# Recommendation tower on one core: nine instead of seven tables looked up on TensorE, ids broadcast by DMA, unrolled gathers, 27-column Gram products

## Chip, core and metric

One core of a Trainium2 chip runs the whole program in one launch. The metric is the device time in microseconds (us), lower is better; of several runs the median counts. The profile is that of one execution.

## What is computed

2048 samples each have 128 dense features and 26 ids. Every id picks a row of 128 floats from its own table (one table of 125000 rows, nine of 12500, ten of 1250, six of 1000). The 26 rows and the dense vector, 27 vectors of a sample, are multiplied with one another, and the 351 different products go with the dense vector into three dense layers. All is float32.

```python
e = jnp.stack([tbl_0[ids[:, 0]], ..., tbl_25[ids[:, 25]]], axis=1)
sd = jnp.einsum('bfd,bd->bf', e, dense)
ss = jnp.einsum('bfd,bgd->bfg', e, e)
z = concatenate([dense, sd, ss[:, iu, ju]], axis=1)
h = concatenate([z, dense], axis=1)
h = maximum(h @ W_top1 + b_top1, 0)
h = maximum(h @ W_top2 + b_top2, 0)
y = h @ W_top3
```

## The kernel before

The batch is cut into 16 tiles of 128 samples, handled as 8 pairs (`TILES`, `PAIRS_OF_TILES`; `q` is 0 or 1 within a pair). A vector reaches the products in one of two ways.

*Gathered.* GpSimd (POOL) issues an indirect DMA for each tile and table that is not picked, 19 a tile, 304 in all (line 302). Each brings 128 rows into a slot of `rows[q]`; slot 0 is the dense vector, loaded by SyncE (SP). The 20 slots of a tile form five groups of four (`GROUPS`), each with a semaphore. TensorE (PE) transposes a group into a PSUM bank (`turn`, line 573), and ScalarE (ACT) copies it to `emb[q]`, the layout in which a sample's 27 vectors lie side by side (`move_turn`). The gather of a group two tiles on waits until that group has been transposed, so `rows` is double buffered. For the pairs after the first this stands in a loop whose waits go against a register, and the tile's ids come by a DMA of their own for each tile, which SP issues once the transposes of the pair before are through (lines 254 to 256).

*Looked up.* The seven smallest tables (`PICKED`, six of 1000 rows and one of 1250) are held in SBUF, 125 rows (`KR`) by 8 or 10 chunks (`CHS`), split in two parts `high` and `low` (ACT line 407, VectorE, DVE, line 506). For a pair of tiles PE copies the ids to 125 partitions by a matmul with the identity (`spread`, line 545, into `psI`), DVE compares them with row numbers and writes a 0/1 matrix (`mark`, line 457, into `hot`), and PE multiplies: one matmul of 256 columns a chunk for `high` and one for `low` (`look`, line 561). Two tables go together: four `look`s a pair of tiles with two `hot` buffers. ACT moves the result of tile 0 to `emb[0]` and of tile 1 to `side` (lines 330, 332), from where DVE copies it to `emb[1]` (`place`, line 469).

Then PE forms the products of each sample (`products`, line 603): the 27 vectors, padded to 32 columns, are the weights and the 27 vectors the moving data, four samples side by side in the array, two PSUM banks a tile. DVE transposes and packs them (`turn_gram`, lines 480 and 488), PE turns the packed features (`turn_features`, line 616), and the dense layers follow (`layer1_dense` 626, `layer1` 635, `layer2` 648, `layer3` 656), a tile late.

The order of every engine is written out by hand. `STAGES` lists, for `q` = 0 and 1, in which order PE passes groups and look-ups, with `layer2` and `layer3` of the tile before in between; `q` = 0 has transposes alone, and all look-ups for the next pair stand in `q` = 1. Three PSUM banks (`psT`) are used in turn, and each passage waits until ACT has moved what its bank held three passages before. `FIRST` and `SPLIT_BEFORE` give the order of the start, in which the tables are loaded through three buffers `raw` by SP (line 267), split, and used for the first pair. `LAST_STAGES` orders the last tile.

```python
STAGES = [[[("turn", 0), ("turn", 1)], [("turn", 2), ("turn", 3)], [("turn", 4)]],
          [[("look", 0), ("turn", 0)], [("turn", 1), ("turn", 2)],
           [("look", 1), ("turn", 3), ("look", 2), ("look", 3), ("turn", 4)]]]
```

Of the kernel before, what the change touches and what calls it, by code (L numbers as in the profile page):

```python
# [28 lines left out]
F16 = mybir.dt.float16  # L29
# [5 lines left out]
D = 128  # L35
# [5 lines left out]
NP = 7  # L41
# [9 lines left out]
SLOT = 32  # L51
P = 128
# [16 lines left out]

LOOK = [list(range(k, min(k + 2, NP))) for k in range(0, NP, 2)]  # L70
LOOKS = len(LOOK)
LOOK_CH = max(sum(CHS[k] for k in ks) for ks in LOOK)
HOTS = 2
assert LOOKS % HOTS == 0
# [8 lines left out]
           [("turn", 1), ("turn", 2)],  # L83
           [("look", 1), ("turn", 3), ("look", 2), ("look", 3), ("turn", 4)]]]
# [3 lines left out]
FIRST = [("look", 0), ("turn", 0), ("turn", 1), ("look", 1), ("turn", 2), ("look", 2), ("look", 3),  # L88
         ("turn", 3), ("turn", 4)]
SPLIT_BEFORE = {("look", 0): [0, 1, 2, 3], ("turn", 0): [4], ("look", 1): [5], ("look", 2): [6]}  # L90
# [6 lines left out]
SPREAD_AT = {(0, "turn", 3): 0, (1, "turn", 0): 2, (1, "look", 2): 3}  # L97
SPREAD_IN_PRODUCTS = 1
# [19 lines left out]
def build(nc, dense, ids, ids_picked, tables, w1_pairs, w1_dense, b1, w2, b2, w3, out):  # L118
    with ExitStack() as ctx:
# [9 lines left out]
        w1d = sb("w1d", [D, 2, H1])  # L129
# [6 lines left out]
        idx = [sb(f"idx{q}", [P, NF], I32) for q in range(2)]  # L136
        rows = [sb(f"rows{q}", [P, NR, D]) for q in range(2)]
        emb = [sb(f"emb{q}", [D, P, SLOT]) for q in range(2)]
# [3 lines left out]
        raw = [sb(f"raw{j}", [KR, max(CHS), D]) for j in range(RAWS)]  # L142
# [4 lines left out]
        row_f = {ch: sb(f"row_f{ch}", [KR, ch]) for ch in sorted(set(CHS))}  # L147
        ids_int = sb("ids_int", [P, TILES * NP], I32)
        ids_h = sb("ids_h", [P, 2 * NP], F16)
        ident_h = sb("ident_h", [P, P], F16)  # L150
        hot = [sb(f"hot{r}", [KR, LOOK_CH, 2 * P], F32R) for r in range(HOTS)]

# [11 lines left out]
        psI = ctx.enter_context(nc.psum_tensor("psI", [P, 2, 2 * P], F32))  # L164
# [6 lines left out]

        h1_whole = [psH1[:, m, :] for m in range(M1)]
# [4 lines left out]
        picks_loaded = sem("picks_loaded")  # L177
# [4 lines left out]
        ids_loaded = [sem(f"ids_loaded{q}") for q in range(2)]  # L182
# [5 lines left out]
        ident_h_ready = sem("ident_h_ready")  # L188
        rows_numbered = sem("rows_numbered")
        row_f_ready = sem("row_f_ready")  # L190
        ids_h_ready = sem("ids_h_ready")
        ids_spread = sem("ids_spread")
# [19 lines left out]
        N_CONSTS = 6  # L212
# [5 lines left out]
        def moved(pair, x):  # L218

            q, kind, g = x  # L220
            if kind == "look":
                return look_moved, LOOKS * pair + (LOOKS + g + 1)
            return turn_moved, 2 * NG * pair + (NG * q + g + 1)
# [24 lines left out]
        @block.sync  # L248
        def _(sp):
            def load(pair, q, fresh):  # L250
                if not fresh:


                    sp.wait_ge(transposed, 2 * NG * pair + (NG * q - NG))
                at = bass.ds((2 * pair + q) * P, P)
                sp.dma_start(idx[q][:, :], ids[at, :]).then_inc(ids_loaded[q], 16)
                sp.dma_start(rows[q][:, 0, :], dense[at, :]).then_inc(dense_loaded[q], 16)

            sp.dma_start(ids_int[:, :], ids_picked).then_inc(picks_loaded, 16)
            load(0, 0, True)  # L260
            for k, f in enumerate(PICKED):
                if k == 2:
                    load(0, 1, True)
# [5 lines left out]
            sp.dma_start(w1d[:, :, :], w1_dense).then_inc(consts_loaded, 16)  # L269
# [5 lines left out]
            with sp.Fori(1, PAIRS_OF_TILES) as pair:  # L275
                load(pair, 0, False)
                load(pair, 1, False)

        @block.gpsimd
        def _(pool):  # L280
# [8 lines left out]
            freed = pool.alloc_register("freed")  # L289

            def gather(pair, q, fresh):
                pool.wait_ge(ids_loaded[q], 16 * pair + 16)
                for g, slots in enumerate(GROUPS):
                    if not fresh:


                        pool.wait_ge(transposed, freed)
                        pool.reg_add(freed, freed, 1)
                    for s in slots:
                        if s > 0:  # L300
# [3 lines left out]
                                in_offset=bass.IndirectOffsetOnAxis(ap=idx[q][:, f:f + 1], axis=0),  # L304
                            ).then_inc(gathered[q][g], 16)

            gather(0, 0, True)
            gather(0, 1, True)
            pool.reg_mov(freed, 1)
            with pool.Fori(1, PAIRS_OF_TILES) as pair:  # L310
                gather(pair, 0, False)
                gather(pair, 1, False)

        @block.scalar
        def _(act):
# [4 lines left out]
            def move_look(pair, g, fresh):  # L320

                bank = psT[BANK[1, "look", g]][:, :, :].rearrange("d (s t) b -> d t s b", t=2)
                act.wait_ge(looked_up, LOOKS * pair + (g + 1))
                if not fresh:
# [4 lines left out]
                ks = LOOK[g]  # L329
                nc.scalar.copy(emb[0][:, :, NR + ks[0]:NR + ks[-1] + 1],  # L330
                               bank[:, 0, 0:len(ks), :].rearrange("d s b -> d b s"))
                nc.scalar.copy(side[:, ks[0]:ks[-1] + 1, :], bank[:, 1, 0:len(ks), :]).then_inc(look_moved, 1)
# [71 lines left out]
            for kind, g in FIRST:  # L404
                for k in SPLIT_BEFORE.get((kind, g), []):
                    act.wait_ge(raw_loaded[k % RAWS], 16 * (k // RAWS + 1))
                    nc.scalar.copy(high[k][:, :, :], raw[k % RAWS][:, 0:CHS[k], :]).then_inc(high_ready, 1)  # L407
                if kind == "look":
                    move_look(0, g, True)
# [29 lines left out]
        def _(dve):  # L439
            def take_ids(pair, fresh):  # L440

                if not fresh:

                    dve.wait_ge(ids_spread, LOOKS * pair)
                nc.vector.tensor_copy(ids_h[:, :],
                                      ids_int[:, bass.ds(2 * NP * pair, 2 * NP)]).then_inc(ids_h_ready, 1)

            def mark(pair, g, fresh):

                dve.wait_ge(ids_spread, LOOKS * pair + (g + 1))  # L450
                if not fresh or g >= HOTS:

                    dve.wait_ge(looked_up, LOOKS * pair + (g + 1 - HOTS))
                at = 0
                for j, k in enumerate(LOOK[g]):
                    ch = CHS[k]
                    last = nc.vector.tensor_tensor(  # L457
                        hot[g % HOTS][:, at:at + ch, :], psI[0:KR, j, :].unsqueeze(1).broadcast_to([KR, ch, 2 * P]),
                        row_f[ch][:, :].unsqueeze(2).broadcast_to([KR, ch, 2 * P]), ALU.is_equal)
                    at += ch  # L460
                last.then_inc(hot_ready, 1)

            def place(pair, fresh):

                dve.wait_ge(look_moved, LOOKS * pair + LOOKS)
# [25 lines left out]
            for q in range(2):  # L491
                nc.vector.memset(emb[q][:, :, NV:SLOT], 0.0).then_inc(pads_zeroed, 1)
            dve.wait_ge(ident_ready, 1)
            nc.vector.tensor_copy(ident_h[:, :], ident[:, :]).then_inc(ident_h_ready, 1)
            dve.wait_ge(rows_numbered, len(row_i))
            for ch in row_i:
                nc.vector.tensor_copy(row_f[ch][:, :], row_i[ch][:, :]).then_inc(row_f_ready, 1)
            dve.wait_ge(row_f_ready, len(row_i))
            dve.wait_ge(picks_loaded, 16)
            take_ids(0, True)  # L500
            for g in range(LOOKS):
                mark(0, g, True)
                for k in LOOK[g]:

                    dve.wait_ge(high_ready, k + 1)
                    nc.vector.tensor_tensor(low[k][:, :, :], raw[k % RAWS][:, 0:CHS[k], :],  # L506
                                            high[k][:, :, :].bitcast(F32), ALU.subtract).then_inc(low_ready, 1)

            def step(pair, q, fresh, looks):

                if looks and q == 0:
                    take_ids(pair + 1, False)
                if q == 0:
                    place(pair, fresh)
                for x in PASSAGE:
                    if looks and x[0] == q and x in SPREAD_AT:
                        mark(pair + 1, SPREAD_AT[x], False)
                if looks and q == 0 and not fresh:
                    mark(pair + 1, SPREAD_IN_PRODUCTS, False)
# [245 lines left out]
```

## Time and profile before

| | |
|---|---|
| Device time, three runs | 420.34, 420.19, 419.47 us (median 420.19) |
| Span of the profiled execution | 419.8 us |
| PE busy | 341.1 us (81%) |
| POOL busy | 296.8 us (71%) |
| DVE busy | 201.1 us (48%) |
| ACT busy | 112.2 us (27%) |
| DMA moved | 27.84 MB, mean 66 GB/s |

The profiled execution has no separate device time listed; its span from the first to the last instruction is 419.8 us, 0.4 us below the median of the runs. Busy shares are means over the start (the first 58 us, in which the tables are loaded), the pairs and the end. POOL's busy time leaves out the fixed pause behind each gather, which the profile calls "issue". For each stage it has to be asked which wait ends last.

### The profile page before, as it was taken

Reading aid. Unit: us, or ns where it says so; the run is one execution under the profiler, and the core shown is the slowest. Engines: PE = TensorE matmul, PEld = TensorE weight load, DVE = VectorE, ACT = ScalarE, POOL = GpSimd, SP = SyncE. Lnnn points to the kernel's source line nnn. Section 1 sums busy time; section 2 is a strip of 40 time slices with the busy share of each in tenths; the row PEclk is TensorE's granted clock in tenths of the full one; section 3 lists DMA queues with packets and bytes.
Section 4 is the critical chain, followed back from the end, with each engine's and each line's share of the span. In section 5 each row is a group of like instructions: output and inputs, shape, how many; then the busy total and the mean of one; then the engine's idle time right before and its main releaser. Section 6 shows DMA issues by size and latency. Waiting matters only on the chain.

```text
span 419.8 us, 14492 instructions
## 1 busy us (share of the span) xinstructions
PE 341.1 (81%) x6336; PEld 319.3 (76%) x6336; DVE 201.1 (48%) x133; ACT 112.2 (27%) x296; POOL 296.8 (71%) x312
## 2 busy tenths in 40 slices
PE   1718577998994899849999399975999589999977
PEld 0707567988993899748999399975899479998866
DVE  5673287256724377043670448512692437704320
ACT  2131211342321413214233123221323141333413
POOL 6777777477777777777777777767777777777700
PEclk9969896999998699987999689995999979999989
DMA  5467321112122221222212222122212122121100
GB/s 117 153 191 186 116 61 52 47 48 63 55 61 55 61 59 56 61 55 62 57 50 67 56 59 59 52 56 55 65 52 65 50 59 61 50 61 53 53 9 2
DMA packets 16340, 27.84 MB, mean 66 GB/s; under 512 B 8096, under 2 KB 10160, under 8 KB 16272
## 3 DMA queue, kind: packets, MB, share of 16 engines
q0 software_dynamic: 9728, 19.94, 17.4%
q1 hardware_dynamic: 6512, 6.81, 5.6%
q8 instruction: 64, 1.05, 1.1%
q14 instruction: 4, 0.03, 0.0%
q10 hardware_dynamic: 32, 0.01, 0.0%
HBM read 26.73 MB, written 0.01 MB: 64 GB/s over the span
## 4 chain that ended last, share of the span: by engine, by line
PE 70%; issue 13%; DMA 9%; POOL 3%; DVE 2%; ACT 2%; ACTq 0%; SPq 0%; POOLq 0%
PE psT L561 24%; PE psG L603 12%; PE psH L635 10%; PE psT L573 9%; DMA raw<-tbl 9%; PE psF L648 8%; POOL rows L302 3%; PE psH L626 3%; PE psF L656 2%; PE psI L545 1%; DVE low L506 1%; PE psF L616 1%; ACT high L407 1%; DVE hot L457 1%; DMA rows<-tbl,idx 1%
## 5 line engine op out<-in xcount | busy, mean ns | idle before, releaser
L302 POOL DMA_INDIRECT rows<-tbl,idx x304 | 295.9, 973 | 100.6 <-issue 88.7
L457 DVE TENSOR_TENSOR hot<-psI,row_f 125x2048 fp32r<-125x2048 f32 (+1 forms) x56 | 130.2, 2361 | 77.9 <-PE psI L545 70.4
L480 DVE STREAM_TRANSPOSE gram<-psG 128x864 f32<-128x864 f32 (+1 forms) x32 | 42.9, 1423 | 106.0 <-PE psG L603 106.0
L561 PE MATMUL psT<-hot,high 125*128 125x256 f32 x464 | 70.3, 297 | 19.0 <-ACT xT L347 9.4
L573 PE MATMUL psT<-ident,rows 128*128 128x128 f32 x320 | 53.7, 303 | 36.3 <-issue 34.5
L561 PEld LDWEIGHTS psT<-hot,high 125*128 125x128 f32 x464 | 62.3, 200 | 21.4 <-ACT xT L347 9.5
L573 PEld LDWEIGHTS psT<-ident,rows 128*128 128x128 f32 x320 | 40.8, 156 | 40.7 <-issue 39.2
L561 PE MATMUL psT<-hot,low 125*128 125x256 f32 x464 | 67.3, 290 | 0.0
L603 PE MATMUL psG<-emb 128*32 128x27 f32 x4096 | 55.5, 196 | 9.6 <-issue 5.5
L341 ACT COPY emb<-psT 128x512 f32<-128x512 f32 x80 | 46.2, 591 | 63.9 <-PE psT L573 62.0
L561 PEld LDWEIGHTS psT<-hot,low 125*128 125x128 f32 x464 | 62.4, 200 | 0.0
L603 PEld LDWEIGHTS psG<-emb 128*32 128x32 f32 x4096 | 46.2, 109 | 19.2 <-issue 14.5
L635 PE MATMUL psH<-feat,w1p 117*128 117x128 f32 x372 | 47.5, 285 | 0.0
L635 PEld LDWEIGHTS psH<-feat,w1p 117*128 117x128 f32 x372 | 44.4, 198 | 0.8 <-ACT feat L361 0.3
L330 ACT COPY emb<-psT 128x256 f32<-128x256 f32 (+1 forms) x32 | 12.3, 383 | 105.5 <-PE psT L561 105.5
L648 PE MATMUL psF<-h,w2s 128*128 128x128 f32 x256 | 39.8, 320 | 0.0
L648 PEld LDWEIGHTS psF<-h,w2s 128*128 128x128 f32 x256 | 38.4, 237 | 0.3 <-ACT h L371 0.2
L371 ACT ACTIVATE h<-psH,b1s 128x128 f32<-128x128 f32 x62 | 17.8, 369 | 64.1 <-PE psH L635 64.1
L545 PE MATMUL psI<-ident_h,ids_h 128*125 128x128 f16 x112 | 12.8, 235 | 11.2 <-DVE hot L457 8.2
L545 PEld LDWEIGHTS psI<-ident_h,ids_h 128*125 128x125 f16 x112 | 11.3, 148 | 11.7 <-DVE hot L457 8.6
L379 ACT ACTIVATE h<-psF,b2s 128x128 f32<-128x128 f32 x32 | 10.0, 363 | 30.4 <-PE psF L648 30.4
L506 DVE TENSOR_TENSOR low<-raw,high 125x1024 fp32r<-125x1024 f32 (+1 forms) x7 | 8.8, 1259 | 18.0 <-ACT high L407 18.0
(34 smaller groups left out, 123.0 us busy)
## 6 DMA issues: line engine op xcount, KB each, us to landing
rows<-tbl,idx POOLq DMA_INDIRECT x304, 2.5
raw<-tbl SPq DMA_DIRECT2D x6, 500.0 KB
rows<-dense SPq DMA_DIRECT2D x16, 64.0 KB
w1p<-w_pairs SPq DMA_DIRECT2D x1, 702.0 KB
raw<-tbl SPq DMA_DIRECT2D x1, 625.0 KB
w1d<-w_dense SPq DMA_DIRECT2D x1, 512.0 KB
w2s<-w SPq DMA_DIRECT2D x1, 512.0 KB
idx<-ids SPq DMA_DIRECT2D x16, 13.0 KB
```

What stands on the lines that cost most here:

```text
L302: pool.indirect_dma_start(out=rows[q][:, s, :], out_offset=None, in_=tables[f], in_offset=bass.IndirectOffsetOnAxis(ap=idx[q][:, f:f + 1], ...
L341: last = nc.scalar.copy(emb[q][:, :, slots[0]:slots[-1] + 1], bank[:, 0:len(slots), :].rearrange("d s b -> d b s"))
L371: nc.scalar.activation(h1[:, m, :], where[m], ACT.Relu, bias=b1s[:, m:m + 1]).then_inc(h1_ready, 1)
L457: last = nc.vector.tensor_tensor(hot[g % HOTS][:, at:at + ch, :], psI[0:KR, j, :].unsqueeze(1).broadcast_to([KR, ch, 2 * P]), row_f[ch][:, ...
L480: nc.vector.transpose(dst, src).then_inc(gram_turned, 1)
L506: nc.vector.tensor_tensor(low[k][:, :, :], raw[k % RAWS][:, 0:CHS[k], :], high[k][:, :, :].bitcast(F32), ALU.subtract).then_inc(low_ready, 1)
L545: last = nc.tensor.matmul(psI[0:KR, j, t * P:(t + 1) * P], ids_h[:, at:at + 1].broadcast_to([P, KR]), ident_h[:, :], start=True, stop=True)
L561: last = nc.tensor.matmul(psT[BANK[1, "look", g]][:, 2 * j:2 * j + 2, :], part[:, c, :], hot[g % HOTS][:, at + c, :], start=(m == 0), stop ...
L573: last = nc.tensor.transpose(psT[BANK[q, "turn", g]][:, j, :], rows[q][:, s, :], ident[:, :])
L603: last = nc.tensor.matmul(psG[c * SLOT:(c + 1) * SLOT, bank, g * NV:(g + 1) * NV], emb[q][:, b, :], emb[q][:, b, 0:NV], start=True, stop=True)
L635: last = nc.tensor.matmul(where[m], w1p[:, k, m * P:(m + 1) * P], feat[:, k, :], start=False, stop=(done is not None and m == ms[-1] and k ...
L648: last = nc.tensor.matmul(psH2[:, m, :], w2s[:, k, m * P:(m + 1) * P], h1[:, k, :], start=(k == 0), stop=(k == M1 - 1))
```

## The change

- Nine tables are looked up (two more of 1250 rows), 17 are gathered, so 272 gathers. The 18 slots form five groups, the last of two.
- The ids of all tiles are loaded at the start in two DMAs (`idx`). The gathers of all pairs are unrolled, and their waits go against constants.
- The ids of a picked table and pair are brought by SP to 128 partitions with a DMA from a row of 256 ids (`load_picks`, into `ids_here`, 32-bit integers, three buffers). `spread` goes. `mark` compares `ids_here` (SBUF) with row numbers that lie in PSUM (`psR`); before, the ids lay in PSUM as float32 and the row numbers in SBUF.
- A `look` is one table, nine a pair of tiles, with three `hot` buffers. DVE writes three of the `hot` matrices behind `place` in `q` = 0, six behind `turn_gram` at the end of `q` = 0.
- A table is loaded in two DMAs, 112 partitions and 13. `w1d` shares a `raw` buffer.
- The products' weights have 27 columns instead of 32; `emb` has 28 slots. The unwritten rows of `psG` are zeroed once.
- `rows` slot 0 is loaded once group 0 of the tile two before has been transposed (before: all groups).

```diff
-NP = 7
+NP = 9
+EMB = 28
-LOOK = [list(range(k, min(k + 2, NP))) for k in range(0, NP, 2)]
-HOTS = 2
+HOTS = 3
           [[("look", 0), ("turn", 0)],
-           [("turn", 1), ("turn", 2)],
-           [("look", 1), ("turn", 3), ("look", 2), ("look", 3), ("turn", 4)]]]
+           [("look", 1), ("turn", 1), ("look", 2), ("turn", 2)],
+           [("look", 3), ("turn", 3), ("look", 4), ("turn", 4)] + [("look", k) for k in range(5, NP)]]]
...
+SPLIT_BEFORE = {0: [0, 1], **{k: [k + 1] for k in range(1, NP - 1)}}
+EVEN = KR // 16 * 16
...
+            def load_picks(pair, k, fresh):
+                if not fresh:
+                    sp.wait_ge(hot_ready, NP * pair + (k + 1 - HOTS))
+                here = picks[bass.ds(NP * pair + k, 1), :].broadcast_to([P, 2 * P])
+                sp.dma_start(ids_here[k % HOTS][:, :], here).then_inc(picks_loaded[k % HOTS], 16)
+            def load_table(k):
+                if k >= RAWS:
                     sp.wait_ge(low_ready, k + 1 - RAWS)
-                sp.dma_start(raw[k % RAWS][:, 0:CHS[k], :],
-                             tables[f].rearrange("(p c) d -> p c d", c=CHS[k])).then_inc(raw_loaded[k % RAWS], 16)
+                rows_of = tables[PICKED[k]].rearrange("(p c) d -> p c d", c=CHS[k])
+                for lo, hi in ((0, EVEN), (EVEN, KR)):
+                    sp.dma_start(raw[k % RAWS][lo:hi, 0:CHS[k], :], rows_of[lo:hi]).then_inc(raw_loaded[k % RAWS], 16)
...
-                    if not fresh:
-                        pool.wait_ge(transposed, freed)
-                        pool.reg_add(freed, freed, 1)
+                    if pair > 0:
+                        pool.wait_ge(transposed, 2 * NG * (pair - 1) + NG * q + g + 1)
...
-            with pool.Fori(1, PAIRS_OF_TILES) as pair:
-                gather(pair, 0, False)
-                gather(pair, 1, False)
+            for pair in range(1, PAIRS_OF_TILES):
+                gather(pair, 0)
+                gather(pair, 1)
...
+            def mark(pair, k, fresh):
+                dve.wait_ge(picks_loaded[k % HOTS], (16 * (NP // HOTS)) * pair + 16 * (k // HOTS + 1))
+                if not fresh or k >= HOTS:
+                    dve.wait_ge(looked_up, NP * pair + (k + 1 - HOTS))
+                ch = CHS[k]
+                nc.vector.tensor_tensor(
+                    hot[k % HOTS][:, 0:ch, :], ids_here[k % HOTS][0:KR, :].unsqueeze(1).broadcast_to([KR, ch, 2 * P]),
+                    psR[0:KR, row_at[ch]:row_at[ch] + ch].unsqueeze(2).broadcast_to([KR, ch, 2 * P]),
+                    ALU.is_equal).then_inc(hot_ready, 1)
...
             def step(pair, q, fresh, looks):
                 if q == 0:
                     place(pair, fresh)
+                    if looks:
+                        for k in range(HOTS):
+                            mark(pair + 1, k, False)
                 turn_gram(pair, q)
+                if looks and q == 0:
+                    for k in range(HOTS, NP):
+                        mark(pair + 1, k, False)
...
-                            psG[c * SLOT:(c + 1) * SLOT, bank, g * NV:(g + 1) * NV],
-                            emb[q][:, b, :], emb[q][:, b, 0:NV], start=True, stop=True)
+                            psG[c * SLOT:c * SLOT + NV, bank, g * NV:(g + 1) * NV],
+                            emb[q][:, b, 0:NV], emb[q][:, b, 0:NV], start=True, stop=True)
```

How the order moves. On PE, in the loop over pairs, the end of the `q` = 1 half, from `layer3` to the dense layers (`psT<-hot` is a chunk of a `look`, `psT<-ident,rows` a transposed group, `psI` the copied ids). Before:

```order
L656 MATMUL psF<-h,w3s 1x128 x2
...
L561 MATMUL psT<-hot,high 128x256 x8
L561 MATMUL psT<-hot,low 128x256 x8
L561 MATMUL psT<-hot,high 128x256 x8
L561 MATMUL psT<-hot,low 128x256 x8
...
L573 MATMUL psT<-ident,rows 128x128 x4
...
L545 MATMUL psI<-ident_h,ids_h 125x128 x2
```

and in the change, from the same place:

```order
L639 MATMUL psF<-h,w3s 1x128 x2
...
L547 MATMUL psT<-hot,high 128x256 x8
L547 MATMUL psT<-hot,low 128x256 x8
...
L558 MATMUL psT<-ident,rows 128x128 x4
...
L547 MATMUL psT<-hot,high 128x256 x8
L547 MATMUL psT<-hot,low 128x256 x8
...
L558 MATMUL psT<-ident,rows 128x128 x2
```

The copies of the ids have gone from between the look-ups, a transposed group stands behind every table as far as groups last, and each `look` has waits of its own.

On DVE, in the loop over pairs, from `place` (`emb<-side`) through the `hot` matrices to the packed products. Before, with the semaphores that each row waits for:

```order
L469 COPY emb<-side 128x128x7 [waits gram_done]
...
L457 TENSOR_TENSOR hot<-psI,row_f 125x2048 [waits looked_up]
L457 TENSOR_TENSOR hot<-psI,row_f 125x2048
...
L457 TENSOR_TENSOR hot<-psI,row_f 125x2048 [waits looked_up,ids_spread]
L457 TENSOR_TENSOR hot<-psI,row_f 125x2048
...
L480 STREAM_TRANSPOSE gram<-psG 128x27x32 [waits packed_ready,gram_done]
```

and in the change:

```order
L480 COPY emb<-side 128x128x9 [waits gram_done]
...
L469 TENSOR_TENSOR hot<-ids_here,psR 125x2048 [waits looked_up]
...
L469 TENSOR_TENSOR hot<-ids_here,psR 125x2048 [waits looked_up]
L469 TENSOR_TENSOR hot<-ids_here,psR 125x2048 [waits looked_up,picks_loaded2]
...
L491 STREAM_TRANSPOSE gram<-psG 128x27x32 [waits packed_ready,gram_done]
```

Three `hot` matrices instead of four stand ahead of the first half's transposes, and none waits for PE to copy ids; six, not three, stand behind them.

## Rows read from the trace of the kernel before

**Rows 1.** Page, part 1: busy us (share of the span) and instructions.

```profile
PE 341.1 (81%) x6336; PEld 319.3 (76%) x6336; DVE 201.1 (48%) x133; ACT 112.2 (27%) x296; POOL 296.8 (71%) x312
```

**Rows 2.** Groups by line and shape: busy us, mean ns of one, idle before and its releaser.

```profile
L302 POOL DMA_INDIRECT rows<-tbl,idx x304 | 295.9, 973 | 100.6 <-issue 88.7 <-DMA idx<-ids 10.1 <-PE psT L573 1.8
```

**Rows 3.** Timeline of POOL (start, length, idle before): in the unrolled start, and in the loop.

```profile
5.85 0.94 POOL L302 DMA_INDIRECT rows<-tbl,idx  x1 [0.30 <-issue]
...
10.84 1.50 POOL L302 DMA_INDIRECT rows<-tbl,idx  x1 [0.30 <-issue]
...
325.51 0.94 POOL L302 DMA_INDIRECT rows<-tbl,idx  x1 [1.18 <-DMA idx<-ids]
```

**Rows 4.** Chain that ended last, in order of time (start, length): the program's start.

```profile
2.15 7.06 DMA raw<-tbl
...
26.09 17.51 DMA raw<-tbl
...
46.56 4.07 PE psT L561 x20
...
50.65 0.37 ACT emb L330
```

**Rows 5.** The chain: a pair, from a look-up on, and the wait behind it.

```profile
115.31 6.23 PE psT L561 x52
121.98 0.89 PE psH L626 x8
...
129.87 4.98 issue
```

**Rows 6.** Stretches: busy us (count) of PE, PEld, DVE, ACT, POOL; granted clock, DMA share, GB/s.

```profile
20.00:26.00 6.00, 1.20 (x13) 1.04 (x11) 2.98 (x4) 1.72 (x4) 4.78 (x5) 0.78 0.45 158
28.00:34.00 6.00, 3.44 (x17) 3.44 (x18) 3.60 (x3) 2.18 (x4) 4.48 (x6) 0.54 1.01 239
```

**Rows 7.** Stretches: the `q` = 1 half of pair 1, the last `q` = 0 half.

```profile
102.84:129.87 27.03, 26.80 (x457) 25.49 (x453) 13.03 (x8) 7.54 (x22) 20.33 (x23) 1.00 0.21 56
...
378.50:391.10 12.60, 12.32 (x331) 11.06 (x331) 4.25 (x4) 5.15 (x14) 9.55 (x11) 1.00 0.19 52
```

**Rows 8.** Groups by line and shape: DVE's work.

```profile
L457 DVE TENSOR_TENSOR hot<-psI,row_f 125x2048 fp32r<-125x2048 f32 x48 | 107.6, 2284 | 61.5 <-PE psI L545 54.0 <-issue 7.5
L480 DVE STREAM_TRANSPOSE gram<-psG 128x864 f32<-128x864 f32 x16 | 29.9, 1870 | 106.0 <-PE psG L603 106.0
L457 DVE TENSOR_TENSOR hot<-psI,row_f 125x2560 fp32r<-125x2560 f32 x8 | 22.6, 2824 | 16.4 <-PE psI L545 16.4
L469 DVE COPY emb<-side 128x896 f32<-128x896 f32 x8 | 9.3, 1162 | 4.9 <-ACT side L332 4.7
L506 DVE TENSOR_TENSOR low<-raw,high 125x1024 fp32r<-125x1024 f32 x6 | 7.3, 1220 | 14.4 <-ACT high L407 14.4
```

**Rows 9.** Groups by line and shape: weight loads of 32 columns and of one.

```profile
L603 PEld LDWEIGHTS psG<-emb 128*32 128x32 f32 x4096 | 46.2, 109 | 19.2 <-issue 14.5
L656 PEld LDWEIGHTS psF<-h,w3s 128*1 128x1 f32 x64 | 4.0, 82 | 4.2 <-ACT h L379 2.2 <-issue 1.0
```

**Rows 10.** Timeline of PE: a copy of ids, what follows it, and a bank of products.

```profile
307.67 0.39 PE L545 MATMUL psI<-ident_h,ids_h 128*125 128x128 f16 x4
307.90 0.61 PE L573 MATMUL psT<-ident,rows 128*128 128x128 f32 x4
308.34 1.95 PE L648 MATMUL psF<-h,w2s 128*128 128x128 f32 x16
...
328.21 1.93 PE L603 MATMUL psG<-emb 128*32 128x27 f32 x128
```

**Rows 11.** Timeline: the last gather's issue, and the transposes that wait for it.

```profile
397.22 0.94 POOL L302 DMA_INDIRECT rows<-tbl,idx  x1 [0.30 <-issue]
...
399.81 0.63 PE L573 MATMUL psT<-ident,rows 128*128 128x128 f32 x4 [1.11 <-DMA rows<-tbl,idx]
```

More of the change, by code:

```diff
@@ L68 @@
 GATHERS = [sum(s > 0 for s in slots) for slots in GROUPS]
-LOOK = [list(range(k, min(k + 2, NP))) for k in range(0, NP, 2)]
-LOOKS = len(LOOK)
-LOOK_CH = max(sum(CHS[k] for k in ks) for ks in LOOK)
-HOTS = 2
-assert LOOKS % HOTS == 0
+HOTS = 3
+assert NP % HOTS == 0
 TBANKS = 3
@@ L115, in pair_rows, with build @@
     return rows
-def build(nc, dense, ids, ids_picked, tables, w1_pairs, w1_dense, b1, w2, b2, w3, out):
+def build(nc, dense, ids, picks, tables, w1_pairs, w1_dense, b1, w2, b2, w3, out):
     with ExitStack() as ctx:
@@ L146, in build @@
         row_i = {ch: sb(f"row_i{ch}", [KR, ch], I32) for ch in sorted(set(CHS))}
[L147 to L151, printed above, removed]
+        ids_here = [sb(f"ids_here{r}", [P, 2 * P], I32) for r in range(HOTS)]
+        hot = [sb(f"hot{r}", [KR, max(CHS), 2 * P], F32R) for r in range(HOTS)]
         side = sb("side", [D, NP, P])
@@ L169, in build @@
         psY = psF[0:1, KT, :]
+        row_at = {ch: sum(c for c in row_i if c < ch) for ch in row_i}
+        w1d = raw[NP % RAWS][:, 0:2 * H1 // D, :].rearrange("d (s c) j -> d s (c j)", s=2)
         h1_whole = [psH1[:, m, :] for m in range(M1)]
@@ L249, in _, with load_dense @@
         def _(sp):
-            def load(pair, q, fresh):
+            def load_dense(pair, q, fresh):
                 if not fresh:
[L254 to L263, printed above, removed]
+                    sp.wait_ge(transposed, 2 * NG * pair + (NG * q + 1 - 2 * NG))
+                sp.dma_start(rows[q][:, 0, :], dense[bass.ds((2 * pair + q) * P, P), :]).then_inc(dense_loaded[q], 16)
+            def load_picks(pair, k, fresh):
[3 more added lines that the diff above has]
+                sp.dma_start(ids_here[k % HOTS][:, :], here).then_inc(picks_loaded[k % HOTS], 16)
@@ new lines, in _ @@
+            sp.dma_start(idx[:, 0, :], ids[:, 0, :]).then_inc(first_ids_loaded, 16)
+            load_picks(0, 0, True)
+            load_table(0)
+            load_dense(0, 0, True)
+            load_picks(0, 1, True)
+            load_table(1)
+            load_picks(0, 2, True)
+            load_table(2)
+            sp.dma_start(idx[:, 1:TILES, :], ids[:, 1:TILES, :]).then_inc(rest_ids_loaded, 16)
+            load_dense(0, 1, True)
+            for k in range(HOTS, NP):
+                load_picks(0, k, False)
+                load_table(k)
@@ L274, in _ @@
             sp.dma_start(w3s[:, :], w3).then_inc(consts_loaded, 16)
-            with sp.Fori(1, PAIRS_OF_TILES) as pair:
-                load(pair, 0, False)
-                load(pair, 1, False)
+            for k in range(HOTS):
+                load_picks(1, k, False)
+            with sp.Fori(1, PAIRS_OF_TILES - 1) as pair:
+                load_dense(pair, 0, False)
+                for k in range(HOTS, 2 * HOTS):
+                    load_picks(pair, k, False)
+                load_dense(pair, 1, False)
+                for k in range(2 * HOTS, NP):
+                    load_picks(pair, k, False)
+                for k in range(HOTS):
+                    load_picks(pair + 1, k, False)
+            final = PAIRS_OF_TILES - 1
+            load_dense(final, 0, False)
+            for k in range(HOTS, 2 * HOTS):
+                load_picks(final, k, False)
+            load_dense(final, 1, False)
+            for k in range(2 * HOTS, NP):
+                load_picks(final, k, False)
         @block.gpsimd
@@ L320, in move_look @@
             def move_look(pair, g, fresh):
-                bank = psT[BANK[1, "look", g]][:, :, :].rearrange("d (s t) b -> d t s b", t=2)
-                act.wait_ge(looked_up, LOOKS * pair + (g + 1))
+                act.wait_ge(looked_up, NP * pair + (g + 1))
                 if not fresh:
@@ L328, in move_look @@
                     act.wait_ge(placed, pair)
[L329 to L332, printed above, removed]
+                nc.scalar.copy(emb[0][:, :, NR + g], psT[BANK[1, "look", g]][:, 0, :])
+                nc.scalar.copy(side[:, g, :], psT[BANK[1, "look", g]][:, 1, :]).then_inc(look_moved, 1)
             def move_turn(pair, q, g, fresh):
@@ L404, in _ @@
             for kind, g in FIRST:
[L405 to L407 removed]
                 if kind == "look":
+                    for k in SPLIT_BEFORE.get(g, []):
+                        act.wait_ge(raw_loaded[k % RAWS], 32 * (k // RAWS + 1))
+                        nc.scalar.copy(high[k][:, :, :], raw[k % RAWS][0:KR, 0:CHS[k], :]).then_inc(high_ready, 1)
                     move_look(0, g, True)
@@ L439, in _ @@
         def _(dve):
[L440 to L461, printed above, removed]
+            def mark(pair, k, fresh):
[7 more added lines that the diff above has]
+                    ALU.is_equal).then_inc(hot_ready, 1)
             def place(pair, fresh):
-                dve.wait_ge(look_moved, LOOKS * pair + LOOKS)
+                dve.wait_ge(look_moved, NP * pair + NP)
                 if not fresh:
@@ L498, in _ @@
             dve.wait_ge(row_f_ready, len(row_i))
[L499 to L507, printed above, removed]
+            for k in range(NP):
+                mark(0, k, True)
+                dve.wait_ge(high_ready, k + 1)
+                nc.vector.tensor_tensor(low[k][:, :, :], raw[k % RAWS][0:KR, 0:CHS[k], :],
+                                        high[k][:, :, :].bitcast(F32), ALU.subtract).then_inc(low_ready, 1)
@@ L509, in step @@
             def step(pair, q, fresh, looks):
-                if looks and q == 0:
-                    take_ids(pair + 1, False)
                 if q == 0:
                     place(pair, fresh)
[L515 to L519, printed above, removed]
+                    if looks:
+                        for k in range(HOTS):
+                            mark(pair + 1, k, False)
@@ L578, in pass_on @@
                     x = (q, kind, g)
-                    if looks and x in SPREAD_AT:
-                        spread(pair + 1, SPREAD_AT[x], False)
                     if (kind == "turn" or looks) and previous(pair, x, looks) is not None:
@@ L679, in step @@
                     layer1(*before(pair, q))
-                if looks and q == 0:
-                    spread(pair + 1, SPREAD_IN_PRODUCTS, False)
                 products(pair, q, 1)
-            pe.wait_ge(ident_h_ready, 1)
-            spread(0, 0, True)
+            pe.wait_ge(ident_ready, 1)
             for kind, g in FIRST:
-                if kind == "look" and g < LOOKS - 1:
-                    spread(0, g + 1, True)
                 x = (1 if kind == "look" else 0, kind, g)
@@ L760 @@
     out = nc.dram_tensor("y", [1, BATCH], F32, kind="ExternalOutput").ap()
-    build(nc, arg["dense"], arg["ids"], arg["ids_picked"], [arg[f"tbl_{f}"] for f in range(NF)], arg["w1_pairs"],
+    build(nc, arg["dense"], arg["ids"], arg["picks"], [arg[f"tbl_{f}"] for f in range(NF)], arg["w1_pairs"],
           arg["w1_dense"], arg["b1"], arg["w2"], arg["b2"], arg["w3"], out)
```

102 lines of the change are left out of this document (39 added, 63 removed).

## The prediction

> **What bounds the kernel now.** I read busy shares, groups by line, POOL's timeline, the chain of waits, then single stretches. By busy share PE leads with 81%, POOL has 71% [rows 1]. That misleads. POOL is busy 295.9 us and pauses 88.7 us behind gathers, 0.305 us for each of 291 [rows 2]; with the 10.1 us for ids and 1.8 us for PE that is 396.5 us, so the gathers run from about 3.3 us to the issue of the last at 397.2 us [rows 3, 11] without a real gap. A gather comes every 0.94 + 0.305 = 1.245 us, in the unrolled start as in the loop [rows 3]. PE waits for them: behind each pair stands a wait such as the 4.98 us at 129.87 us [rows 5]. So the middle is POOL's. The start, up to the first products, is the tables': the chain is table load, split, look-up, and the last table lands at 26.09 + 17.51 = 43.6 us [rows 4].
>
> With 17 gathers a tile POOL needs less, while PE gets two tables more. The question is which is then longer.
>
> **POOL after.** 272 x 1.245 = 338.6 us. Busy time above 304 x 0.94 is 10.1 us: gathers beside a DVE operation with two SBUF operands are longer (1.50 us beside a `low` [rows 3]). Two `low` more make that 11. From 3.3 us the last gather is issued at 351.7 us, and 2.6 us later [rows 11] its group can be transposed: 354.3 us. The wait for ids disappears. Unrolling itself I cost at nothing: the unrolled rows have the loop's pitch.
>
> **PE after, one pair.** The `q` = 1 half of pair 1, at full clock and with no wait for a gather, took 27.03 us [rows 7]. Out go six copies of ids at 0.23 / 4 us (307.67 to 307.90 [rows 10]), 0.35 us, and two transposes at 0.44 / 4 us (307.90 to 308.34), 0.22 us. In come 40 chunk matmuls (two tables, 10 chunks, two parts) at 6.23 / 52 = 0.12 us [rows 5], 4.8 us. That is 31.25 us. The `q` = 0 half took 12.60 us in the last pair, where it holds no id copies [rows 7]; less two transposes 12.4 us. A pair: **43.65 us**. POOL needs 34 x 1.245 + 0.6 = 42.9 us, so PE is the longer by a little.
>
> Products with 27 columns: loads of 32 columns show 109 ns, of one 82 ns [rows 9], so five columns are worth 27 / 31 x 5 = 4.4 ns, at most 2.2 us a pair for 512 loads. The other end is nothing: a bank takes 1.93 us for 128 loads [rows 10], 15 ns each, far below either duration, and 14.5 us of idle before them is "issue" [rows 9]: instructions arrive no faster. I take nothing, as the pace row is nearest. The Trainium skill (TensorE: Matmul & The Clock Gate, LDWEIGHTS) has a load's time go with its columns, which would make the gain real; what that gives is the first rival.
>
> Does DVE keep up? Nine `mark`s are 6 x 2.28 + 3 x 2.82 = 22.1 us [rows 8], `place` 1.16 x 9/7 = 1.5 us, `turn_gram` 4.25 - 1.16 = 3.1 us (the stretch with one `place` [rows 7]) twice: 29.8 of 43.65 us. In order: in the `q` = 0 half `turn_gram`, `place` and three `mark`s end at 3.1 + 1.5 + 6.8 = 11.4 us, before the products do (12.4). In the other half `turn_gram` ends at 3.1, `mark` 3 at 5.4 us; PE asks for it after three tables, three groups and two layers, past 9 us. The later `mark`s wait for `looked_up` of three tables back and follow at most 2.8 us apart; PE's tables take 1.9 to 2.4 us. It fits with about 1 us left. `mark` with integer ids in SBUF and row numbers in PSUM has no row. Ends: as now, 1.1 ns an element, or as STREAM_TRANSPOSE, 1870 / 864 = 2.16 ns [rows 8], DVE's slowest row here. I take 1.1, since one operand was in PSUM before as well.
>
> ACT makes nine pairs of short copies instead of four longer ones, about 3 us more a pair, beside PE; it is busy 27% [rows 1]. The banks come round every third passage, so a copy has over 2 us. The broadcasts add 9 x 128 KB a pair, 27 GB/s beside 57 [rows 7]; SP asks for one when the `mark` three back is done, over 5 us ahead; landing should be some 3 us, like a gather. SP issues eleven DMAs a pair instead of four, and each broadcast's wait for a `hot` holds up what is queued behind it: the next broadcasts and the two dense loads, which are wanted half a pair later. If that cover failed, each `look` would wait by as much as its ids are late.
>
> **The start.** A table load alone moves little: 158 GB/s with the gathers at a DMA share of 0.45, against 239 GB/s at 1.01 while the 128-partition constants load too [rows 6]. The 125-partition loads thus use few of the 16 engines; 112 partitions should spread as the constants do. 239 less the gathers' 52 (64 KB in 1.245 us) is 187 GB/s, 2.7 us a table. The Trainium skill (DMA: Bandwidth & Descriptors, Rules for kernel authors) says of two transfers to disjoint partitions that they serialize and that one is better; its section on why a semaphore counts 16 takes the engines from the largest divisor up to 16 of the partitions, 5 for 125 and 16 for 112. By the first rule the time is that of the second rival, by the other mine; the shares above speak for the other.
>
> Then DVE sets the start. Table 0: asked for at 2.6 us, landed at 2.6 + 2.7 + 2 = 7.3; cast and `low` were 46.56 - 43.6 = 2.96 us for ten chunks [rows 4], 2.4 for eight: 9.7 us. Then five times 2.28 + 1.22 and three times 2.82 + 1.53 (1.22 x 10/8) [rows 8], 30.5 us, and 1 us for ACT, whose casts stand behind copies of look-ups at half clock: last `low` at 41.2 us. Look-up 2.4, copies 0.5 [rows 4]: 44.1. `place` 1.5, three `mark`s 6.8, `turn_gram` 3.1, six `mark`s 15.3, last look-up 2.4: 73.2. Rest of that half as from 121.98 to 129.87 us [rows 5], 7.9: pair 1 begins at **81.1 us**. The first products (two banks, some 5 us cold) lie beside the `mark`s.
>
> POOL then has tile 2 ready at 3.3 + 51 x 1.245 + 7 + 2.6 = 76.4 us, 5 us ahead, and gains 0.75 us a pair, so PE seldom waits and keeps its clock.
>
> **The sum.** 81.1 + 6 x 43.65 = 343.0; last `q` = 0 half 12.4: 355.4. From there 419.8 - 391.1 = 28.7 us [rows 7], less the 1.11 us wait [rows 11] and two transposes: 27.4, giving 382.8 us. PE wants the last group near 363 us; POOL delivers at 354.3. The span is 419.8 us and the median 0.4 us more, so **383 us**, against 420.19.
>
> **Rivals.**
> - *POOL stays the bound.* If the products gain their 2.2 us, or the start is shorter by 8, PE waits for the last gather: 354.3 + (419.8 - 399.81) + 0.4 = **375 us**, the floor. For it: both sums lie within 2%. Against: the products' pace.
> - *The tables load as slowly as before.* Seven landed in 43.6 us, the first at 2.15 + 7.06 = 9.2 us [rows 4] and six in the 34.4 us behind it, 5.7 us each; two more of 625 KB take 14. Last `low` at 60.6 instead of 41.2: **402 us**. Against: rows 6.
> - *Single tables are handed over with waits.* Nine `look`s wait each for its `mark` and its bank. At 0.3 us each, 2.7 a pair: about **400 us**. For: the DVE margin is 1 us. Against: PE stands behind no such wait now in the full-clock half (0.2 us idle of 27).
> - *`mark` slows and DVE becomes the bound, slower than before.* At 2.16 ns an element (4.4 and 5.5 us) the start grows by 42, a pair takes 50.9 us: **469 us**. With a factor f on `mark` the time is 123 + 177 f, above 420 from f = 1.68 on, that is 3.8 us for 2048 elements.
>
> **The numbers.** Mine 0.58 (377 to 389: 3 us in the start, 0.5 us a pair), POOL's floor 0.17, slow tables 0.08, handovers 0.12, slow `mark` 0.05. Mine and the floor hold 0.75, the milder handovers the rest: 374 to 395. Faster by over 0.2% (0.8 us, about what a measurement of this kernel can tell from none): all but slow `mark` and part of a handover gone far worse, 0.95; within 0.2%: 0.01; slower: 0.04.
>
> **What would show it.** Right: PE waits behind a pair under 1 us, looks at 0.12 us a chunk, granted clock near 1; tables land under 4 us apart without wait on `raw`; pair 1 begins near 81 us; `mark` 2.28 us; PE the chain nearly throughout. Wrong: "issue" before the transposes as now (POOL's floor); PE idle behind `hot` or ACT's copies; `mark` over 3 us; DMA share near 0.45 while tables load alone.

## The result, and the profile after

The changed kernel took 386.62 us (median of four runs, 383.82 to 387.23), the kernel before 420.26 us beside it (419.47 to 424.95): a ratio of 0.918, interval 0.914 to 0.922. The forecast was 383, its range 374 to 395. The profiled execution took 386.7 us with a span of 384.9; its mean granted clock is 0.991, before 0.914. Some executions ran in a slower state; medians and ranges below include them, ratios and their intervals leave them out (two of the four of e2, its profiled one among them, one each of e6 and e8).

The page of the kernel after, part 1 and groups by line:

```profile
PE 348.7 (91%) x6512; PEld 327.2 (85%) x6512; DVE 248.6 (65%) x141; ACT 128.5 (33%) x378; POOL 270.4 (70%) x280
...
L326 POOL DMA_INDIRECT rows<-tbl,idx x272 | 269.5, 991 | 83.7 <-issue 81.7
L469 DVE TENSOR_TENSOR hot<-ids_here,psR 125x2048 fp32r<-125x2048 int32 (+1 forms) x72 | 174.6, 2463 | 14.5 <-PE psT L547 9.9
```

They answer to [rows 1, 2, 8]. Of POOL's 83.7 us of idle time ahead of gathers 81.7 are its fixed pause now; PE is busy 91%. By shape a `mark` takes 2286 and 2817 ns, as before.

Stretches of the kernel after (columns as in [rows 6]): the table loads alone, pair 1, two pairs of the middle, the last `q` = 0 half, the tail:

```profile
20.00:26.00 6.00, 4.56 (x36) 4.34 (x36) 6.00 (x5) 3.14 (x5) 5.01 (x4) 1.00 1.06 253
...
80.06:128.00 47.94, 44.64 (x816) 41.92 (x815) 29.60 (x16) 14.62 (x46) 36.36 (x39) 0.96 0.34 81
128.00:171.90 43.90, 42.86 (x815) 40.46 (x815) 29.62 (x17) 14.71 (x46) 33.54 (x35) 1.00 0.34 82
171.90:215.80 43.90, 42.95 (x814) 40.46 (x814) 29.73 (x17) 14.68 (x46) 33.23 (x36) 1.00 0.33 81
...
347.42:359.02 11.60, 11.49 (x330) 10.52 (x330) 4.55 (x4) 4.86 (x14) 5.96 (x6) 1.00 0.15 39
359.02:384.90 25.88, 20.79 (x412) 18.56 (x404) 6.40 (x6) 8.57 (x26) 0.00 (x0) 1.00 0.01 3
```

The first row answers to the first of [rows 6]: a DMA share of 1.06 for 0.45, and DVE busy throughout. The others give the sum term by term:

| Term | forecast | measured |
|---|---|---|
| pair 1 begins | 81.1 | 80.06 |
| pair 1 | 43.65 | 47.94 |
| pairs 2 to 6 | 218.25 | 219.42 |
| last `q` = 0 half | 12.4 | 11.60 |
| rest | 27.4 | 25.88 |
| outside the span | 0.4 | 1.8 |

So far this looks like a forecast with small errors. One view does not fit its reasons. PE's timeline at the head of a pair (start, length, idle before), before and after:

```profile
127.77 2.10 PE L603 MATMUL psG<-emb 128*32 128x27 f32 x128
134.84 0.69 PE L573 MATMUL psT<-ident,rows 128*128 128x128 f32 x2 [4.98 <-issue]
137.49 1.44 PE L573 MATMUL psT<-ident,rows 128*128 128x128 f32 x6 [1.97 <-issue]
```

```profile
169.51 1.92 PE L586 MATMUL psG<-emb 128*27 128x27 f32 x128
171.85 1.09 PE L558 MATMUL psT<-ident,rows 128*128 128x128 f32 x8 [0.43 <-issue]
```

The 4.98 us were read as a wait for gathers. But POOL's timeline before has the three gathers that this transpose needs (the 77th to 79th, behind 76 of four tiles) here:

```profile
108.23 0.94 POOL L302 DMA_INDIRECT rows<-tbl,idx  x1 [0.30 <-issue]
109.48 0.94 POOL L302 DMA_INDIRECT rows<-tbl,idx  x1 [0.30 <-issue]
110.72 0.94 POOL L302 DMA_INDIRECT rows<-tbl,idx  x1 [0.30 <-issue]
```

They were issued some 19 us before PE stopped at 129.87, and land in 2.5 to 2.9 us; SP asked for the group's dense vector at 94.76 us. "issue" means that the profile shows nothing that was waited for. What else differs is in the DMA queues. The kernel before as a whole, then in one round (173 to 215 us), then the kernel after as a whole:

```profile
q8 instruction: 64, 1.05, 1.1%
```

```profile
q8 instruction: 9, 0.15, 1.5%
```

```profile
q8 instruction: 19, 0.31, 0.3%
```

Each row gives packets, MB and share of time. These are packets of program code, 16 KB each (0.31 MB / 19); e8, e9, e10 and e12 below change PE's program alone and change their number, so they are PE's. Before, they come in every round of PE's loop. After, 13 come up to 128 us, none from there to 340 us, and six in the tail.

### The profile page after: what moved, and what is told of

It reads as the page before. It is cut to its first block, busy times and chain, and to the rows that moved or that the text cites. A ratio compares the mean times of both kernels' runs of the same rounds, so it can differ in the third digit from the quotient of the medians.

```text
span 384.9 us, 15086 instructions
## 1 busy us (share of the span) xinstructions
PE 348.7 (91%) x6512; PEld 327.2 (85%) x6512; DVE 248.6 (65%) x141; ACT 128.5 (33%) x378; POOL 270.4 (70%) x280
## 4 chain that ended last, share of the span: by engine, by line
PE 79%; DVE 7%; DMA 6%; issue 6%; SPq 1%; ACT 1%; DVEq 0%
PE psT L547 32%; PE psG L586 13%; PE psH L618 12%; PE psT L558 8%; PE psF L631 7%; DVE hot L469 4%; PE psH L609 3%; DMA raw<-tbl 3%; DMA ids_here<-picks 3%; PE psF L639 2%; DVE low L511 1%; PE psF L599 1%; DVE gram L491 1%; ACT high L430 1%; PE psT L618 0%
## 5 line engine op out<-in xcount | busy, mean ns | idle before, releaser
L326 POOL DMA_INDIRECT rows<-tbl,idx x272 | 269.5, 991 | 83.7 <-issue 81.7
L469 DVE TENSOR_TENSOR hot<-ids_here,psR 125x2048 fp32r<-125x2048 int32 (+1 forms) x72 | 174.6, 2463 | 14.5 <-PE psT L547 9.9
L547 PE MATMUL psT<-hot,high 125*128 125x256 f32 x624 | 93.3, 294 | 19.7 <-DVE low L511 17.1
L547 PEld LDWEIGHTS psT<-hot,high 125*128 125x128 f32 x624 | 81.2, 194 | 23.6 <-issue 16.4
L547 PE MATMUL psT<-hot,low 125*128 125x256 f32 x624 | 87.6, 284 | 0.0
L353 ACT COPY emb<-psT 128x128 f32<-128x128 f32 x72 | 29.5, 410 | 129.2 <-PE psT L547 129.2
L586 PE MATMUL psG<-emb 128*27 128x27 f32 x4096 | 54.0, 194 | 11.3 <-issue 7.0
L586 PEld LDWEIGHTS psG<-emb 128*27 128x27 f32 x4096 | 44.9, 104 | 20.9 <-issue 15.8
L363 ACT COPY emb<-psT 128x512 f32<-128x512 f32 (+1 forms) x80 | 43.5, 556 | 18.4 <-PE psT L558 18.4
L354 ACT COPY side<-psT 128x128 f32<-128x128 f32 x72 | 24.1, 335 | 0.0
L430 ACT CAST high<-raw 125x1024 fp32r<-125x1024 f32 (+1 forms) x9 | 10.1, 1122 | 15.2 <-DMA raw<-tbl 15.1
```

The costliest lines, as they stand in the source:

```text
L326: pool.indirect_dma_start(out=rows[q][:, s, :], out_offset=None, in_=tables[f], in_offset=bass.IndirectOffsetOnAxis(ap=idx[:, tile, f:f + ...
L353: nc.scalar.copy(emb[0][:, :, NR + g], psT[BANK[1, "look", g]][:, 0, :])
L354: nc.scalar.copy(side[:, g, :], psT[BANK[1, "look", g]][:, 1, :]).then_inc(look_moved, 1)
L363: last = nc.scalar.copy(emb[q][:, :, slots[0]:slots[-1] + 1], bank[:, 0:len(slots), :].rearrange("d s b -> d b s"))
L469: nc.vector.tensor_tensor(hot[k % HOTS][:, 0:ch, :], ids_here[k % HOTS][0:KR, :].unsqueeze(1).broadcast_to([KR, ch, 2 * P]), psR[0:KR, row ...
L547: last = nc.tensor.matmul(psT[BANK[1, "look", k]][:, 0:2, :], part[:, c, :], hot[k % HOTS][:, c, :], start=(m == 0), stop=(m == len(parts) ...
```

## The experiments

**Does each edit do what the sum says?** Theory: the split table loads shorten the start, row numbers in PSUM keep DVE out of the gathers' way, 27 columns bring nothing, the ninth table moves the bound from POOL to PE. In the change, one part undone at a time (e7 adds two operations of VectorE a pair instead, into table buffers that are no longer used; the edits are shortened):

```diff
 e1: -  for lo, hi in ((0, EVEN), (EVEN, KR)):
     +  for lo, hi in ((0, KR),):
 e2: -  psR = ctx.enter_context(nc.psum_tensor("psR", [P, 512], F32))
     +  psR = sb("row_f", [P, 32])
 e3: -  emb[q][:, b, 0:NV], emb[q][:, b, 0:NV], start=True, stop=True)
     +  emb[q][:, b, :], emb[q][:, b, 0:NV], start=True, stop=True)
     -EMB = 28
     +EMB = 32
 e4: -NP = 9, HOTS = 3
     +NP = 8, HOTS = 4
 e7: +  if not fresh and k in (4, 5):
     +      nc.vector.tensor_tensor(
     +          raw[k - 3][0:KR, 0:8, :], high[0][:, :, :].bitcast(F32),
     +          psR[0:KR, 0:8].unsqueeze(2).broadcast_to([KR, 8, P]), ALU.is_equal)
```

> The change with each table loaded in one DMA of 125 partitions, as before. Theory (few DMA engines for 125 partitions, and the start of PE is on the path): tables land some 5.7 us apart, the last low ends near 60 us instead of 39.6, all of PE's work moves by 20 us: about 406 us. DMA share while tables load alone 0.45 to 0.5. Rival (two transfers serialize, the split gives nothing): the last low stays near 40 us, 386 to 387 us.

410.39 us (408.72 to 411.3), where about 406 was expected. In the stretch of the first row above one DMA a table gives:

```profile
20.00:26.00 6.00, 4.07 (x23) 3.70 (x22) 4.13 (x3) 2.09 (x5) 4.51 (x5) 0.57 0.51 168
```

The split is worth 24 us, all of it in the start: the last `low` ends at 64.56 us for 39.61. The prediction set two rules of the Trainium skill (DMA: Bandwidth & Descriptors) against each other; the share of 0.51 against 1.06 decides against the one in Rules for kernel authors for 125 partitions.

> The change with the row numbers in SBUF, so that each mark has two SBUF operands. Theory (a gather stands still beside a DVE operation with two SBUF operands: 0.56 us were lost in 0.69 us of overlap with a low): the nine marks, 21.9 us a pair, cost the gathers 10 to 17 us a pair, POOL becomes the bound with 53 to 60 us a pair: 455 to 500 us. Rival 1 (about half a us for each mark whatever its length): 47 us a pair, about 413 us. Rival 2 (no effect, only low does that): 386 to 387 us. mark itself stays at 2.28 us in all of them.

502.28 us (493.34 to 509.02), ratio to before 1.179. Its groups by line:

```profile
L469 DVE TENSOR_TENSOR hot<-ids_here,row_f 125x2048 fp32r<-125x2048 int32 (+1 forms) x72 | 176.1, 2467 | 66.3 <-PE psT L547 62.5 <-DMA ids_here<-picks 3.4
...
L326 POOL DMA_INDIRECT rows<-tbl,idx x272 | 392.6, 1443 | 83.8 <-issue 80.8 <-PE psT L558 1.8 <-DMA idx<-ids 1.2
```

`mark` is not slower (2467 ns for 2463); the gathers are, 1443 ns for 991, 123 us in all. With `mark` reading both operands from SBUF, the gathers beside it are held up. The Trainium skill (GPSIMD Engine Reference, Specifications) names such contention; the rows agree.

> The change with 32-column weights in the products and 32 slots in emb again. Theory (the products run at the pace at which instructions arrive): no difference, within 1.5 us of 386.6; a bank of products 1.8 to 1.9 us in both. Rival (weight loads of five columns more cost 4.4 ns each on PE's path, 512 a pair): 2.2 us a pair longer, 15 us: about 401 us.

386.4 us (385.25 to 389.84): nothing, though the loads take 109 ns again for 104.

> The change with eight looked-up tables (18 gathered) and four hot buffers. Theory (PE's pair is 43.9 us with nine and falls by 2.4 - 0.2 to 41.7; POOL's rises from 42.9 to 36 x 1.245 + 0.6 = 45.4): POOL is the bound again: 3 + 288 x 1.245 + 11 = 372.6 us to the end of the last gather, its transposes 1.7 us later, 20 us of tail, 1.8 us outside the span: about 396 us, with waits of PE before the transposes of 2 to 4 us a pair. Rival (PE stays the bound or the balance lies elsewhere): 372 to 380 us.

397.78 us (397.45 to 399.22). PE's waits:

```profile
PE psT L560 <- DMA rows<-tbl,idx: 23.7, 10, 3.8
```

This is how a wait for gathers looks: with the DMA's name. With eight tables POOL binds, with nine PE.

> The change with two further DVE operations of 1.22 us a pair, behind mark 4 and mark 5 (they write where nothing reads). Theory (the last mark ends 0.9 us before PE asks for it): 0.8 us later a pair, 5 to 6 us: about 392 us. Rival 1 (DVE is already on PE's path): 2.4 us a pair, 404 us. Rival 2 (the margin is larger than 2.4 us): 386 to 387 us.

392.07 us (390.86 to 392.74): two short operations, 2.4 us a pair, cost 5.5 us in all, some 0.8 in each of seven pairs. So about 1.6 us of the 2.4 fell into DVE's margin, where the forecast had about 1 us.

**Which limit was the kernel before at?** Theory then: POOL alone. So in the kernel before the tables were split alone (e5), and the ids loaded once with unrolled gathers alone (e6):

```diff
 e5: +for lo, hi in ((0, EVEN), (EVEN, KR)):
     +    sp.dma_start(raw[k % RAWS][lo:hi, 0:CHS[k], :], rows_of[lo:hi]).then_inc(raw_loaded[k % RAWS], 16)
 e6: -pool.wait_ge(ids_loaded[q], 16 * pair + 16)
     +in_offset=bass.IndirectOffsetOnAxis(ap=idx[:, tile, f:f + 1], axis=0),
     +for pair in range(1, PAIRS_OF_TILES):
```

> The kernel before with only the tables loaded in two DMAs, 112 and 13 partitions. Theory (the gathers run without a gap from the start, so the middle and the end are POOL's): the last low ends near 35 us instead of 46.4, PE waits more behind the first pairs, and the time stays at 419 to 421 us. Rival (the start is on the path of the end): 409 to 411 us.

> The kernel before with only the ids loaded in two DMAs at the start and the gathers unrolled against constants. Theory: the waits for ids (10.1 us, of which 7 x 0.3 are the usual pause) go and nothing else, POOL stays the bound: 411 to 413 us. Rival (the unrolled gathers issue faster or slower than the loop's): more than 3 us away from that.

Both missed. e5 gave 414.96 us (412.9 to 417.15), ratio 0.985 (0.978 to 0.992), a gain of some 6 where none was expected. e6 gave 419.75 us (416.88 to 423.8), ratio 0.997 (0.993 to 1.001), no gain where 9 to 11 were. In e6 POOL had done what it should, the last gather issued at 391.32 us instead of 397.22 [rows 11]. PE's waits in e6:

```profile
PE psT L571 <- issue: 35.2, 12, 4.8
```

Before they were 34.5 us, 12 times. The gathers came 6 us earlier and the waits did not move: they are not the gathers'. The theory fell. In e5 the split reached further than the start: POOL waits 1.7 us for ids there instead of 10.1, and its last gather is issued at 391.38 us, for SP asks for a tile's ids once PE is through with an earlier pair, and PE was earlier.

> The change with PE's loop over pairs unrolled, same order. In the change pair 1 takes 47.9 us, with 2.64 us of issue in the products and half the clock behind it, pairs 2 to 6 take 43.9 each; gaps of 2 us also stand in the products ahead of and behind the loop. Theory (instructions that PE has not run before arrive slower than the products need them): such a gap in most pairs, 2 to 5 us each: 395 to 410 us. Rival (it is the entry into the loop alone): the gap of pair 1 goes, 382 to 384 us.

```diff
-            with pe.Fori(1, PAIRS_OF_TILES - 1) as pair:
+            for pair in range(1, PAIRS_OF_TILES - 1):
```

386.59 us (383.36 to 389.4) with 51 packets: as the change, between the two expectations. Straight code comes in at no cost that shows in the time, so packets alone don't cost it; the jump back was left as a suspect.

**Is it the loop's place?** A round of PE's loop before is 792 matmuls (6336 / 8) with a weight load each and some 55 other instructions, about 1640; after, 814 and about 1690. The Trainium skill (Runtime: NRT & Kernel Launch, Instruction fetch mechanics) gives PE a memory of 2048 instructions, filled in blocks of 256, 16 KiB each. The packets' 16 KB agree with the block. The same section says that a taken branch whose target lies outside the current window of two pages forces a fetch and a stall. The trace does not agree with that: after's loop jumps back over about 1690 instructions in every round, and no packet comes from 128 to 340 us. So the branch alone is not enough. By the block's size, an estimate, a loop of 1640 or 1690 instructions lies across seven blocks or eight, by where it begins. Where it does no view shows; the packets of three kernels (before, after, e4) fit one common offset if eight are refetched and seven kept. Waits on a count long reached move the loop without touching anything else, two to an instruction (e9 in the kernel before, e10 and e12 in the changed one; e11 is e6 with the waits of e9):

```diff
 e9:  +  for _ in range(144): pe.wait_ge(ident_h_ready, 1)
 e10: +  for _ in range(200): pe.wait_ge(ident_ready, 1)
 e12: +  for _ in range(400): pe.wait_ge(ident_ready, 1)
```

> The kernel before, with 144 waits (72 instructions on TensorE) on a count that is long reached, put in where TensorE idles for the first marks (3.74 to 8.32 us); nothing else moves, and all that changes is where TensorE's loop lies in its program. Theory (the 4.9 and 1.9 us that TensorE stands at the head of each pair are the loop's instructions being fetched again, and whether they are depends on how many blocks of 256 instructions, 16 KB each, the loop lies across): the loop now lies across seven blocks and not eight, the packets of the instruction queue fall from 64 to about 19, the issue time ahead of the transposes from 34.5 us to under 5, TensorE runs ahead, and GpSimd's gathers alone set the end: about 412 to 416 us. Rival (the waits at the head of a pair belong to the gathers, or to the branch itself): no change, 418 to 423 us, 64 packets.

> The changed kernel, with 200 waits (100 instructions on TensorE) on a count that is long reached, put in ahead of its first product, where it idles for the first table (to 9.88 us); nothing else moves. Theory: the loop, which lay across seven blocks of 256 instructions, lies across eight, is fetched again in every round as in the kernel before (about 9 packets of 16 KB a pair, 64 in all), and each of six pairs takes some 7 us more, and more where the clock falls after the wait: 425 to 445 us, slower than the kernel before. Rival (the loop's place in the program does not matter): 384 to 389 us, 19 packets.

> The kernel before with the ids loaded once and the gathers unrolled, and with the 144 waits: neither the fetch nor the loads of ids in the way. Theory: with the ids once alone the last gather was issued 6 us earlier and the time stayed, since TensorE was as late; with both, the end is that of the gathers, last issued at about 391 us, and some 21 us of tail: 411 to 414 us, TensorE's waits at the head of a pair gone or standing against a gather by name. Rival (POOL is not what binds once the fetch is gone): below 408 us. If the fetch is untouched by the place of the loop: 418 to 422 us as with the ids alone.

> The changed kernel with 400 such waits (200 instructions) in place of 200. The 200 waits delayed TensorE's first product by 2.5 us (12.42 us for 9.88) and cost 53 us; the question is whether the loop's place in blocks of 256 instructions does that, or simply more instructions ahead of the loop. Theory (place): the loop has moved on to the beginning of a block and lies across seven again, so it is not fetched again (19 or 20 packets) and the time is that of the change plus the delay of the first product by some 3 to 7 us: 387 to 395 us, far below the 439 us of half as many waits. Rival (a longer program, or the waits themselves): 439 us or above, 64 packets or more.

| | us (range) | packets |
|---|---|---|
| e9 | 419.71 (416.92 to 421.96) | 19 |
| e10 | 439.36 (435.27 to 440.85) | 65 |
| e11 | 414.08 (412.84 to 415.05) | 19 |
| e12 | 395.47 (393.36 to 396.08) | 20 |

e10 is the changed kernel with nothing added but waits that are met, and it is slower than the kernel before: 1.041 (1.034 to 1.047). The head of one of its pairs, the instruction queue from 184 to 191 us, in which PE stands there, and the pair ahead of it:

```profile
183.51 1.27 PE L586 MATMUL psG<-emb 128*27 128x27 f32 x128
189.71 0.68 PE L558 MATMUL psT<-ident,rows 128*128 128x128 f32 x2 [4.92 <-issue]
```

```profile
q8 instruction: 3, 0.05, 4.0%
```

```profile
133.82:184.79 50.97, 43.93 (x814) 41.63 (x814) 29.46 (x16) 14.74 (x46) 36.91 (x39) 0.97 0.33 79
```

A stop like the 4.98 us of the kernel before is back, and a pair takes 50.97 us, not 43.90. These three packets are all that any DMA moves from 184 to 191 us, so no gather, dense vector or id comes in while PE stands. e12 has twice the waits and loses them again, so it is the place and not the length: 44 us less than e10, though its first product starts at 23.34 us (after: 9.88, e10: 12.42). That delay, 13.5 us, is more than the 8.9 us that it has over the change; it was forecast at 3 to 7 us, and the 395.47 are half a microsecond above the range given.

e9 shows the other side: the same transpose as at 134.84 us in the kernel before, and its PE waits:

```profile
129.15 1.09 PE L573 MATMUL psT<-ident,rows 128*128 128x128 f32 x8 [0.17 <-issue]
```

```profile
PE psT L573 <- DMA rows<-tbl,idx: 33.2, 12, 4.4
```

At that pair no wait is left; over the kernel the idle time comes back with the gathers' name, and the time hardly moves, 0.996 (0.993 to 1.000), where 412 to 416 was expected: POOL still waits 6.3 us for ids and issues its last gather at 393.70 us. e11 takes both limits away, and only then 0.984 (0.980 to 0.989) is left. The kernel before stood at two limits at once, PE with a fetch in every round and POOL with its gathers and ids, and lifting either one showed the other; in e5, where PE's start and POOL's ids both moved, the time moved as well.

## Why the prediction came out as it did

- **The step that failed** is "PE waits for them: behind each pair stands a wait such as the 4.98 us". The wait was not for gathers (e6) but came and went with the place of PE's loop and with its instruction packets (e9, e10, e12): instruction fetch. And "the middle is POOL's" was half of it. PE's 43.65 us a pair was built from halves without that wait ([rows 7], the second of them outside the loop) and so assumed that it would go. It went because of where the new loop came to lie (across seven blocks, by the estimate above), which nothing in the argument knew; that 383 came so near was luck in this part. At e10's place the time would have been 439, slower than before, by a mechanism that was no rival; 0.04 for slower was too little.
- **POOL's count held.** The last gather was issued at 353.96 us (351.7 forecast), PE took its group at 366.02 without a wait, and e4 is POOL-bound as the count has it. The floor of 375 was not reached, since PE was the longer.
- **Pair 1 was mis-sized**, 47.94 for 43.65 us. PE stops 2.64 us at 92.36 us in the products, with nothing named, and the stretch behind has half clock in part (0.87 from 92.36 to 106 us). The first round still fetches, seven packets from 80 to 128 us, one of them in this stop, and the forecast had no term for it. That the fetch alone makes the stop is not shown: unrolled (e8), with as many packets, PE stops 0.8 us there.
- **The start held**, 80.06 for 81.1 us, by the step given: the loads spread, and DVE sets the pace (e1). Of the handovers little came, 0.23 us a pair (43.88 for 43.65), and e7 puts DVE's margin at about 1.6 us for 1.
- **27 columns at nothing held** (e3), and so did an unchanged `mark`; that its operand had to be in PSUM for the gathers' sake (e2) was not said.
- **The ends were off both ways**: the last half 0.8 and the rest 1.5 us shorter, the time outside the span 1.8 us instead of 0.4, which had set a span against the median of other runs.

## What to carry to other kernels

A wait marked "issue" at the head of a loop round is nobody's until it has been checked: see whether the data it seems to wait for had landed, and count the instruction queue's packets per round. With a loop as long as this one, about 1690 instructions, 100 more ahead of it moved the time by 53 us, more than the whole change was worth; unrolled (e8) the place cost nothing here. Two limits of nearly equal length hide each other: when lifting one shows no gain, lift both before dropping either.

## What was not expected of the hardware

The same changed kernel took 386.6, 439.4 and 395.5 us with 0, 100 and 200 idle instructions ahead of its loop. A refetched round took 7.1 us more (50.97 - 43.90). Moving 18 row numbers a partition from PSUM to SBUF cost some 110 us (e2, the ratio 1.179 against 0.918), none of it on the engine that reads them. What stays open is the absolute place of the loop: seven against eight blocks fits six placings (before, after, e4, e9, e10, e12), but no view shows a block's bounds.
